# Expert gating moved from VectorE to GpSimd, its gate rows spread by DMA, in a fused attention and expert kernel

### What is the reference?

```python
x = _L0_conv_ref(x, ...)              # group norm, softmax attention over 4096 tokens, x + o
t = _to_tokens(x)                     # (4, 4096, 128)
# prefix attention, 8 heads
kv = silu(einsum('btd,ed->bte', _ln_t(t), W_kv)); k, v = kv[..., 0], kv[..., 1]
s = einsum('hd,bthd->bth', q_proj, k)
e = exp(s - cummax(s)); t = t + mean_h(cumsum(e * v) / cumsum(e))
# experts: E = 8, the best 2 for each token
p = softmax(_ln_t(t) @ router_w + router_b); top_p, top_i = top_k(p, 2); top_p /= sum(top_p)
t = t + sum_k(top_p * (_ln_t(t) @ expert_w + expert_b)[top_i])
x = _from_tokens(t, x)
```

### Which lines change?

GpSimd, not VectorE, multiplies the tokens by the gate, for every expert of the first 26 blocks; of the last six, VectorE takes the odd experts. The gate row comes from memory: ScalarE's copy of the turned gates is written out once a super, and each block reads it back spread over 128 partitions in two DMAs of four experts (1 MB each). The selector matmuls and their two banks are gone; the banks go to values (three in place of two) and expert sums (two in place of one). Products run three places later in a slot, expert matmuls five. GpSimd adds a head one place later. In the row chain, maxima and shift stand together at place 0, sums and inverse at 3, the weights at 4 (before: 0, 1, 3, 4, 5), and most gate steps one place sooner.

```diff
-    V_LAG, F_LAG = 5, 11
+    V_LAG, F_LAG, G_LAG, X_LAG = 5, 11, 3, 5
+    FREE = NBLK - (F_LAG - V_LAG)
...
+        gb = sb("gate_b", [C, 2, HALF, TOK])
-        gt = sb("gt", [C, 2, TOK], F32R)
+        gt = sb("gt", [C, TOK], F32R)
-        v_ps = psum("v_ps", [C, 2, BANK])
+        v_ps = psum("v_ps", [C, 3, BANK])
-        g_ps = psum("g_ps", [C, 2, BANK])
-        mo_ps = psum("mo_ps", [C, BANK])
+        mo_ps = psum("mo_ps", [C, 2, BANK])
...
+        def by_vector(f, e):
+            return f >= FREE and e % 2 == 1
...
+            def gate_rows(s):
+                sp.wait_ge(gr_act, s + 1)
+                for b in range(B):
+                    sp.dma_start(gates_d[s, b, :, :], l_sb[QUAD * b:QUAD * b + E, :]).then_inc(gr_out, 16)
+            def gate_spread(i, j):
+                s, b, cols = place(i)
+                sp.wait_ge(gr_out, 16 * B * (s + 1))
+                if i:
+                    sp.wait_ge(xg_pool, pool_gated(i - 1, HALF * (j + 1) - 1))
+                    after(sp, xg_dve, vector_gated(i - 1, HALF * (j + 1) - 1))
+                sp.dma_start(gb[:, j, :, :].rearrange("p e n -> p (e n)"),
+                             gates_d[s, b:b + 1, HALF * j:HALF * (j + 1), :].rearrange("o e n -> o (e n)")
+                             .to_broadcast([C, HALF * TOK])).then_inc(gb_in[j], 16)
...
+            def gated(f, e):                      # on GpSimd
+                pool.wait_ge(gb_in[e // HALF], 16 * (f + 1))
+                after(pool, x_pe, f * E + e - 2)
+                if e == 0:
+                    pool.wait_ge(t2_dve, f + 1)
+                nc.gpsimd.tensor_tensor(xg[:, (f * E + e) % 3, :], gb[:, e // HALF, e % HALF, :], tv[:, f % NV, :],
+                                        ALU.mult).then_inc(xg_pool, 1)
...
+                    if h == 0 and stage(v - 1):
+                        add_head(v - 1, HEADS - 1)
+                    if stage(f - 1) and h < G_LAG and not by_vector(f - 1, E + h - G_LAG):
+                        gated(f - 1, E + h - G_LAG)
+                    if stage(f) and h >= G_LAG and not by_vector(f, h - G_LAG):
+                        gated(f, h - G_LAG)
...
-                after(pe, y_dve, v * HEADS + h - 1)
-                project(v_ps[:, h % 2, :], h, 1, v).then_inc(v_pe, 1)
+                after(pe, y_dve, v * HEADS + h - 2)
+                project(value_bank(v, h), h, 1, v).then_inc(v_pe, 1)
-            def spread(f, e):
...
-                        expert(f, h)
+                    if stage(f - 1) and h < X_LAG:
+                        expert(f - 1, E + h - X_LAG)
+                    if stage(f) and h >= X_LAG:
+                        if h == X_LAG:
+                            expert_bias(f)
+                        expert(f, h - X_LAG)
...
-                        if h == 1:
                             shifted(s)
                         if h == 3:
                             sums(s)
+                            inverse(s)
                         if h == 4:
-                            inverse(s)
-                        if h == 5:
                             new_weights(s)
```

More of the change, by code:

```diff
@@ L805, in scan_attention_and_experts @@
     out_v = out.rearrange("b c h w -> b c (h w)")
+    gates_d = nc.dram_tensor("gate_rows", (SUPERS, B, E, TOK), F32, kind="Internal").ap()
     rows_d = nc.dram_tensor("weight_rows", (SUPERS, B * 2, HALF, TOK), F32, kind="Internal").ap()
@@ L826, in scan_attention_and_experts @@
         rbias = sb("rbias", [C, E])
-        sel = sb("sel", [C, B, E], F32R)
         late = sb("late", [C, E])
@@ L876, in scan_attention_and_experts @@
             sem(n) for n in ("var2_dve", "msq2_act", "ln2_act", "rst2_act", "gate", "th_act"))
-        gt_pe, gt_act, g_pe, xg_dve, x_pe, out_dve = (
-            sem(n) for n in ("gt_pe", "gt_act", "g_pe", "xg_dve", "x_pe", "out_dve"))
+        gt_pe, gt_act, gr_act, gr_out, xg_pool, xg_dve, x_pe, out_dve = (
+            sem(n) for n in ("gt_pe", "gt_act", "gr_act", "gr_out", "xg_pool", "xg_dve", "x_pe", "out_dve"))
+        gb_in = [sem(f"gb_in{i}") for i in range(2)]
+        clr = sem("clr")
         block = ctx.enter_context(nc.Block())
@@ L894, in two_banks, with value_bank @@
             return k < V_LAG
+        def value_bank(v, h):
+            return v_ps[:, (v * HEADS + h) % 3, :]
         def key_bank(k, h):
@@ L900, in turned, with vector_gated, pool_gated @@
             return st_ps[:].rearrange("p (g r) -> p g r", r=QUAD)
+        def by_vector(f, e):
+            return f >= FREE and e % 2 == 1
+        def vector_gated(f, e):
+            return max(f - FREE, 0) * (E // 2) + ((e + 1) // 2 if f >= FREE else 0)
+        def pool_gated(f, e):
+            return f * E + e + 1 - vector_gated(f, e)
         def rows_at(j):
@@ L965, in _ @@
                 k, v, f = j, j - V_LAG, j - F_LAG
-                if stage(f - 1):
-                    store(f - 1)
                 if stage(v + 1) and j % B != 0:
@@ L977, in _ @@
                     norm_spread(k + 2)
+                if stage(f):
+                    gate_spread(f, 1)
                 if rows_at(j) is not None:
@@ L983, in _ @@
                     weight_spread(v + 1, 1)
+                if stage(f - 1):
+                    store(f - 1)
+                if stage(f + 1):
+                    if (f + 1) % B == 0:
+                        gate_rows((f + 1) // B)
+                    gate_spread(f + 1, 0)
             for r in range(NV):
@@ L1031, in _ @@
             nc.gpsimd.memset(eb_lo[:].bitcast(F32), 0.0).then_inc(cst2, 1)
-            for j in range(STEPS):
-                k, v = j, j - V_LAG
+            nc.gpsimd.memset(g32[:], 0.0).then_inc(clr, 1)
+            for j in range(STEPS + 1):
+                k, v, f = j, j - V_LAG, j - F_LAG
                 for h in range(HEADS):
+                    if h == 0 and stage(v - 1):
[4 more added lines that the diff above has]
+                        gated(f, h - G_LAG)
                     if stage(k + 1) and h == 1:
@@ L1039, in _ @@
                         low(k + 1)
-                    if stage(v):
-                        add_head(v, h)
+                    if stage(v) and h:
+                        add_head(v, h - 1)
         @block.tensor
@@ L1064, in logits @@
                 if s == 0:
-                    pe.wait_ge(cst3, 5)
+                    pe.wait_ge(cst3, 4)
                 for b in range(B):
@@ L1115, in row_sums @@
                     mm.then_inc(s_pe, 1)
-            def spread(f, e):
[L1118 to L1123, removed]
             def expert_bias(f):
                 s, b, cols = place(f)
-                after(pe, out_dve, f)
-                pe.matmul(mo_ps[:], eb_hi[:, b, :], gt[:, s % 2, :], start=True, stop=False)
-                pe.matmul(mo_ps[:], eb_lo[:, b, :], gt[:, s % 2, :], start=False, stop=False)
+                after(pe, out_dve, f - 1)
+                pe.wait_ge(gt_act, s + 1)
+                pe.matmul(mo_ps[:, f % 2, :], eb_hi[:, b, :], gt[:], start=True, stop=False)
+                pe.matmul(mo_ps[:, f % 2, :], eb_lo[:, b, :], gt[:], start=False, stop=False)
             def expert(f, e):
-                pe.wait_ge(xg_dve, f * E + e + 1)
-                pe.matmul(mo_ps[:], ew[:, e, :], xg[:, e % 3, :], start=False, stop=(e == E - 1)).then_inc(x_pe, 1)
-            for j in range(STEPS):
+                if by_vector(f, e):
+                    pe.wait_ge(xg_dve, vector_gated(f, e))
+                else:
+                    pe.wait_ge(xg_pool, pool_gated(f, e))
+                pe.matmul(mo_ps[:, f % 2, :], ew[:, e, :], xg[:, (f * E + e) % 3, :], start=False, stop=(e == E - 1)).then_inc(x_pe, 1)
+            for j in range(STEPS + 1):
                 k, v, f = j, j - V_LAG, j - F_LAG
                 for h in range(HEADS):
-                    if stage(f) and h == 0:
-                        spread(f, 0)
                     if stage(v):
                         value(v, h)
-                    if stage(f) and h + 1 < E:
-                        spread(f, h + 1)
                     if stage(k - 1) and h == 0:
@@ L1157, in _ @@
                         turn_logits(norm2_at(j, 1))
-                    if stage(f):
-                        if h == 0:
+                    if stage(f - 1) and h < X_LAG:
+                        expert(f - 1, E + h - X_LAG)
+                    if stage(f) and h >= X_LAG:
+                        if h == X_LAG:
                             expert_bias(f)
-                        expert(f, h)
-                    if norm2_at(j, 2) is not None and h == 7:
+                        expert(f, h - X_LAG)
+                    if norm2_at(j, 2) is not None and h == 6:
                         turn_gates(norm2_at(j, 2))
@@ L1198, in silu_value @@
                 act.wait_ge(v_pe, v * HEADS + h + 1)
-                nc.scalar.activation(v_ps[:, h % 2, :], v_ps[:, h % 2, :], ACT.Silu).then_inc(v_act, 1)
```

(50 more changed lines are left out.)

### What does the profiler show before the change?

How to read it: one execution, slowest core, us unless ns; L and a number is a source line. 1 busy time by engine, 2 the same in 40 slices (tenths; PEclk the granted TensorE clock), 3 DMA queues, 4 the chain that set the end, 5 groups by cost and what they waited for, 6 DMA issues and landing times. The chain is left out here.

```text
span 2829.3 us, 37348 instructions
## 1 busy us (share of the span) xinstructions
PE 2642.4 (93%) x11107; PEld 1901.2 (67%) x11107; DVE 2260.3 (80%) x3458; ACT 1840.3 (65%) x3367; POOL 1767.4 (62%) x1455
## 2 busy tenths in 40 slices
PE   6999999999999999999999999968799899899788
PEld 2888877788877788887788887734355455455334
DVE  4788887788887788887778888617888888898995
ACT  4667677666677667667766667757766666655540
POOL 3677777777776777776777777825544444444340
PEclk8999999999999999999999999989999999999999
DMA  1000000100000010000001001014332333223210
GB/s 63 5 12 8 12 12 8 38 9 16 8 8 12 8 42 8 12 12 8 8 12 34 8 11 43 16 50 165 124 120 105 116 112 117 106 71 131 98 71 26
DMA packets 48378, 130.76 MB, mean 46 GB/s; under 512 B 11472, under 2 KB 14096, under 8 KB 38960
## 3 DMA queue, kind: packets, MB, share of 16 engines
q1 hardware_dynamic: 48176, 128.39, 13.5%
HBM read 110.94 MB, written 17.43 MB: 45 GB/s over the span
## 5 line engine op out<-in xcount | busy, mean ns | idle before, releaser
L224 POOL TENSOR_TENSOR p_lo<-pf,p_hi 128x512 fp32r<-128x512 f32 x1024 | 1320.5, 1293 | 432.6 <-ACT p_hi L502 430.3
L497 ACT ACTIVATE pf<-s_ps 128x512 f32<-128x512 f32 x1024 | 612.9, 599 | 529.5 <-PE s_ps L376 528.3
L632 DVE TENSOR_REDUCE mx<-m_ps 128x1 f32<-128x512 f32 x1024 | 702.1, 687 | 302.6 <-PE m_ps L359 298.5
L648 DVE TENSOR_TENSOR sum_ps<-sum_ps,pf 128x512 f32<-128x512 f32 x960 | 661.1, 689 | 21.1 <-ACT pf L497 20.8
L502 ACT CAST p_hi<-pf 128x512 fp32r<-128x512 f32 x1024 | 627.5, 613 | 0.0
L1011 POOL TENSOR_TENSOR acc<-acc,ay 128x512 f32<-128x512 f32 x192 | 255.8, 1332 | 280.6 <-DVE ay L1326 280.1
L374 PE MATMUL s_ps<-q_hi,kd_hi 128*128 128x512 f32 x1024 | 427.2, 417 | 0.0
L359 PE MATMUL m_ps<-w_both,q_hi 128*128 128x512 f32 x1024 | 405.5, 398 | 12.1 <-DVE mx L632 6.2
L388 PE MATMUL om_ps<-p_hi,v_hi 128*128 128x512 f32 x1024 | 401.3, 392 | 4.7 <-POOL p_lo L224 4.7
L376 PE MATMUL s_ps<-q_lo,kd_hi 128*128 128x512 f32 x1024 | 399.6, 390 | 0.0
L375 PE MATMUL s_ps<-q_hi,kd_lo 128*128 128x512 f32 x1024 | 399.5, 390 | 0.0
(11 more groups left out here) (205 smaller groups left out, 3586.9 us busy)
## 6 DMA issues: line engine op xcount, KB each, us to landing
bq<-weight_rows SPq DMA_DIRECT2D x64, 1024.0 KB, 4.9
xb<-in_x_dram SPq DMA_DIRECT2D x8, 1024.0 KB, 6.4
rb_sb<-inverse_rows SPq DMA_DIRECT2D x32, 256.0 KB, 3.7
tokens<-xb SPq DMA_DIRECT2D x32, 256.0 KB, 2.0
tp<-tokens SPq DMA_DIRECT2D x32, 256.0 KB, 5.1
rb<-norm_rows SPq DMA_DIRECT2D x32, 256.0 KB, 4.1
tv<-tokens SPq DMA_DIRECT2D x32, 256.0 KB, 5.3
out_dram<-tv SPq DMA_DIRECT2D x32, 256.0 KB, 2.3
```

The costliest lines, as they stand in the source:

```text
L224: nc.gpsimd.tensor_tensor(p_lo[:, r, :], pf[:, r, :], p_hi[:, r, :].bitcast(F32), ALU.subtract).then_inc(lo_done, 1)
L497: nc.scalar.activation(pf[:, g % RING, :], s_ps[:, g % 2, :], ACT.Exp, scale=SCALE).then_inc(exp_done, 1)
L632: nc.vector.tensor_reduce(mx[:, n % 2, sub, chunk:chunk + 1], m_ps[:, j % 2, :], AX.X, ALU.max).then_inc(m_max, 1)
L648: nc.vector.tensor_tensor(sum_ps[:], sum_ps[:], p, ALU.add).then_inc(sum_done, 1)
```

### What were the times without the change?

| | before |
|---|---|
| median of three runs | 2835.81 us |
| profiled execution | 2831.05 us |
| its span | 2829.3 us, granted clock 0.981 |
| TensorE (PE) busy | 2642.4 us, 93% |
| VectorE (DVE) busy | 2260.3 us, 80% |
| ScalarE (ACT) busy | 1840.3 us, 65% |
| GpSimd (POOL) busy | 1767.4 us, 62% |
| DMA bytes | 130.76 MB |

### What did the forecast say?

The prediction took VectorE to set the pace before the change and GpSimd to be the fullest engine after, at about 24.8 us a slot. Sum: 2836 - 65 (slots) + 5 (drain), about 2776 us, range 2742 to 2815 us.

### Faster or slower?

New time over old: 0.9643, so faster.

The changed kernel takes 2731.72 us (median of four runs, 2727.43 to 2739.55), against 2835.32 us for the kernel before on the same chip: a ratio of 0.9643, 95% interval 0.9617 to 0.9669, so 103.6 us less. The forecast was 2776 us with a range from 2742 us: the direction was right, the gain was 104 us and not 60.

A forecast was written before the change was run, and what follows sets the result against it.

The forecast's parts named there:

- their price on GpSimd: In the 26 blocks beside values: eight products a slot on GpSimd, priced like its 128x512 adds at 1336 ns, 10.7 us a slot.
- the slot of 24.8 us: Second-half loop beside values: a slot falls from 27.3 to about 24.8 us, 2.5 us times 26, some 65 us gained.
- the fullest at 22.4 us: Busy time a slot beside values: GpSimd 11.7 + 10.7 = 22.4 us, above TensorE's 20.9 and VectorE's 18.5.
- The banks and the row chain: Row chain, with the weight spread behind it, starts one head sooner but shares queues with broadcasts: counted nothing; value bank unpriced.
- The matmuls that went: In the 26 blocks beside values: TensorE loses eight spread matmuls of 443 ns, at most 3.5 us a slot, 24.4 to 20.9.
- The drain: After the values: later experts lengthen it by about five experts of 0.9 us, 5 us.
- the gate rows would just keep up: In the drain: two gate halves of 1 MB, each like a 4.85 us weight spread, match TensorE's ten us a block.
- The way to the other side: GpSimd's products run longer or wait, 28 us a slot, kernel about 2860 us; chance of slower by over 0.2%: 0.09.

### Why was the prediction right in direction and wrong in size?

The loop of the second half runs in slots of eight heads, one block of 512 tokens each. 26 of its slots hold experts beside the values. Four slots make a "super": the first holds the row chain (VectorE's few operations on the score rows), the second the expert logits, the third the choice of the gates, the fourth none of these.

**The main cause of the gain.** Eight products a block left VectorE's list, which had been busy for 24.5 of 27.8 us a slot, for GpSimd, which had been idle for more than half of it. With all else as changed, but the products made by VectorE, the kernel took 2811.8 us and VectorE was 97% busy: 80 of the 104 us were gone. This is an upper bound, since a product from the new gate rows takes VectorE 0.89 us and not the old 0.68; that difference, eight times in 26 slots, can be some 44 of the 80 us (an estimate from these means). That moving the products would gain was forecast rightly, as was their price on GpSimd (forecast at the 1.336 us of its adds, measured 1.319 us). The move does not pay alone: with one bank for expert sums in place of two, the kernel took 2800.1 us, and 68 of the 104 us were gone.

**The step that failed: the slot of 24.8 us.** The forecast added up each engine's work in a slot, found GpSimd the fullest at 22.4 us, added some waiting, and took GpSimd's list for the pace of every slot: 27.3 us less 2.5. The slot before was right (27.1 us, as a mean over the 26 slots), the slot after was 23.5 us. In 26 slots that is 92 us and not 65, the largest part of the 44 us by which the forecast missed. Four things in it:

- *GpSimd is not the fullest by itself.* Its sum came out (22.3 us), but TensorE was busy for 22.5 us a slot and not 20.9, and VectorE for 20.8 and not 18.5. Operations overlap in the trace (26.6 us of VectorE's made 24.5 us of busy time a slot before), so that taking 5.4 us of them away lowered the busy time by 3.7.
- *GpSimd does not set the pace, though it is 91% busy.* An added 33 us of products on GpSimd made the 26 slots only 4.7 us longer, and one product a block taken off it changed nothing (2731.3 us). The bound changes with the kind of slot. In the fourth slot it is TensorE: eight matmuls of 0.23 us put back lengthened it by 1.8 us. In the third it is VectorE: 1.4 us added lengthened it by 1.5. The first two wait on ScalarE's table loads: without those loads they took 1.5 and 2.7 us less, and the kernel 2705.4 us. GpSimd is close behind in the first: it is busy for 98% of it, and a product more lengthened it by 1.0 us. A product less in the first two slots alone did not shorten it. A product less in every slot did, by 1.0 us, but the third and the fourth grew by as much together.
- *The banks and the row chain were counted as nothing.* The forecast said so of the row chain, and did not price the third bank for values. With both undone the kernel took 2761.3 us, so they are worth 29.6 us, two thirds of the miss; 7 of these lie in the first six slots, where no experts run and the forecast saw no gain at all (10 us were measured). Without the two, a slot beside keys took 24.8 us, the forecast's figure, and one of all 26 took 24.3. That it fits is no sign that the reasoning did: no run of that kernel shows GpSimd setting its pace.
- *The last five slots were priced like the others.* No keys are made in them, which takes work off GpSimd and TensorE alike. They went from 25.0 to 21.5 us, a gain of 17.6 us in all and not 12.5.

How much of the gain comes from running the products three places and the expert matmuls five places later in a slot stays open: no run put these places back.

**The matmuls that went.** The forecast took 3.5 us a slot of selector matmuls off TensorE and let nothing follow from it, as GpSimd was fuller. Put back as eight matmuls of the same size they cost 16.2 us. TensorE was close enough to its limit to matter, above all in the fourth slot of a super. It was busy for all of that slot's 22.8 us already before the change. The slot took 19.0 us after it, and still 23.2 us without the selector matmuls but with the products on VectorE: there, both had to go.

**The drain** (the experts left when the values are done). Forecast 5 us longer, from figures that stand in no row; measured 1.2 us longer, in one execution of each kernel, while drains with the same code varied by 8 us. That the gate rows would just keep up there, two halves of 1 MB a block, did not quite hold. In the last 72 us the products waited for them:

```profile
L1043 POOL TENSOR_TENSOR xg<-gate_b,tv 128x512 f32<-128x512 f32 x27 | 36.8, 1372 | 28.5 <-PE mo_ps L1180 18.6 <-DMA gate_b<-gate_rows 9.9
L1389 DVE TENSOR_TENSOR xg<-gate_b,tv 128x512 f32<-128x512 f32 x24 | 21.4, 893 | 33.7 <-PE mo_ps L1180 21.8 <-issue 6.8 <-DMA gate_b<-gate_rows 5.1
```

In the loop they did keep up: 0.2 us of waits in 600 us.

**The way to the other side** was that GpSimd would take 28 us a slot, as its products run longer or wait. Its operations did run longer beside VectorE, but few of them: 54 of its 507 two-input operations beside values and in the drain took over 1.45 us.

**A part that the forecast passed over.** With one bank for expert sums the kernel took 2800.1 us, since TensorE, which runs ahead of VectorE, waited 4 us at a time for an add of 0.67 us. The gains of the parts do not add up: undone one by one, the products' place, the bank for sums, the bank for values and the row chain cost 80, 68, 23.5 and 17 us, 189 us in all, for a change worth 104. What a part is worth depends on the others: the row chain alone, in the kernel before, gave 5 us.

### What carries over to other kernels?

Where a pipeline's slots hold different extras, work out the bound of each kind of slot, not of the average: here TensorE bound one kind, VectorE another, and ScalarE's table loads held up two, while GpSimd, 91% busy, was not shown to set the pace of any by itself. Adding about a microsecond of harmless work to one engine, spread over the slot, and looking at which slots get longer, tells that in one run each. Six matmuls in one lump cost 27.7 us, eight spread out 16.2. A second buffer between two in-order engines is to be priced by how far the one runs ahead of the other (waits of 4 us here), not by the operation it waits for (0.67 us).

### What was not expected of the hardware?

VectorE and GpSimd hold each other up where VectorE reads two operands from SBUF, and in some operations with one. In the changed kernel VectorE's products and scans with one operand in PSUM took 0.68 and 1.28 us, whether GpSimd ran or not. Its operations with two SBUF operands, 0.66 to 0.69 us when undisturbed, took up to 1.78 us. One with a single SBUF operand (L1449, 16 columns) took 0.17 us once with GpSimd idle and 0.93 to 1.30 us all seven times beside it. VectorE, from the timeline of the changed kernel:

```profile
2229.12 1.30 DVE L1449 TENSOR_SCALAR share<-share 128x16 f32<-128x16 f32 x1
...
2276.28 1.54 DVE L1360 TENSOR_TENSOR b_r<-b_r,e_r 128x512 f32<-128x512 f32 x1
...
2290.91 1.77 DVE L1382 SCALAR_TENSOR_TENSOR tv<-acc,tv 128x512 f32<-128x512 f32 x1
...
2677.82 0.17 DVE L1449 TENSOR_SCALAR share<-share 128x16 f32<-128x16 f32 x1
```

and GpSimd:

```profile
2229.10 1.29 POOL L1043 TENSOR_TENSOR xg<-gate_b,tv 128x512 f32<-128x512 f32 x1
...
2275.98 1.29 POOL L1035 TENSOR_TENSOR xl<-xf,xh 128x512 fp32r<-128x512 f32 x1
2277.21 1.76 POOL L1055 TENSOR_TENSOR acc<-acc,ay 128x512 f32<-128x512 f32 x1
...
2290.65 1.47 POOL L1055 TENSOR_TENSOR acc<-ay 128x512 f32<-128x512 f32 x1
2292.08 1.72 POOL L1043 TENSOR_TENSOR xg<-gate_b,tv 128x512 f32<-128x512 f32 x1
```

VectorE's two with two operands end at 2277.82 and 2292.68 us, each 0.55 us after a GpSimd operation has ended (2277.27 and 2292.12), and the GpSimd operation behind it is 0.4 to 0.5 us longer than its usual 1.28. Of the 63 products and sums of that kind (L1360, L1382, L1389) beside values and in the drain, 27 took over 0.9 us, and all 27 ended 0.55 us behind the end of a GpSimd operation. The one with a single operand ended 0.03 us behind one, all seven times. The one stands until the other is through. The Trainium skill says this in "SBUF — State Buffer", section "Who interferes with whom": a VectorE instruction with two SBUF inputs contends with a GpSimd instruction that reads SBUF, and the ports that they share are an exclusive lock. The trace agrees, with the 27 stretched operations that ended 0.55 us behind GpSimd's.

It also prices a choice that the diff does not show: the old product read its gate from PSUM and took 0.68 us, undisturbed. The same product made by VectorE from the spread rows, all eight of a block, took 0.89 us on the mean, and GpSimd's adds beside it 1.60 us in place of 1.34.
